# Four linear-attention layers on eight cores: the tokens cut 256, 384, 384, then 512s, the late units' keys computed first, and the late queries placed inside the start of the token loop

### Which function is being tuned?

```python
for i in range(4):
    q, k, v = x @ Wq[i] + bq[i], x @ Wk[i] + bk[i], x @ Wv[i] + bv[i]
    Q, K = elu(q) + 1, elu(k) + 1
    KV = sum over all tokens of K * v          # one number for each channel
    Ksum = sum over all tokens of K
    V = Q * KV * (1 / (Q * Ksum + 1e-6))
    a = gelu(gelu(V @ Wo[i] + bo[i]))
    x = layernorm(a + x) * ln1_s[i] + ln1_b[i]
    f = gelu(gelu(x @ W1[i] + b1[i]) @ W2[i] + b2[i])
    x = layernorm(f + x) * ln2_s[i] + ln2_b[i]
```

### Which lines change?

The tiles of layers 0 to 2 become 256, 384, 384 and six of 512. The keys of the last three units (k6, k7, k8, in layer 3 k6 to k8 after k5) are computed before their values, and their exponentials are kept in `hf`, `ga` and `f2`, which are idle then. The total of the keys is formed on its own; GpSimd computes the denominators of tiles 0 and 1 from it, and VectorE inverts those of tile 0, while the remaining value products run. Query 6 joins the projection, query 7 runs at the start of the prologue, and query 8 runs in two halves on both sides of tile 0's transposes. The exponentials of queries 7 and 8 move into turn 3 of ScalarE. Products with Wo, and the first two of the hidden layer in each turn, run all their high terms before the low ones. VectorE inverts, instead of computing whole values, ahead of tile 0's norm, and forms `x_l` before the last quotient. In turn 0, both halves of tile 2's value are computed, and the steps of tile 1's attention come later.

```diff
-TILES = ((0, T // 2),) + tuple((t * T - T // 2, T) for t in range(1, NT)) + ((N - T // 2, T // 2),)
+FIRST_TILES = (256, 384, 384)
+TILES = tuple((sum(FIRST_TILES[:t]), w) for t, w in enumerate(FIRST_TILES)) + tuple((t * T, T) for t in range(2, NT))
...
+        def after_keys(L):
+            if L == LAYERS - 1:
+                return [("k", 5, 4), ("k", 6, 0), ("k", 7, 2), ("k", 8, 6), ("v", 5, 4), ("v", 6, 0), ("v", 7, 2), ("v", 8, 6)]
+            return [("k", 6, 4), ("k", 7, 0), ("k", 8, 2), ("v", 6, 6), ("q", 6, 4), ("v", 7, 0), ("v", 8, 2), ("q", 7, 6), ("q", 8, 2)]
...
+            if not in_ring(L, kind, u):
+                return (hf, ga, f2)[ahead(L)[-3:].index(u)], None
...
-            return {0: (1, 3, 7), 1: (2, 5, 7)}.get(j, (0, 4, 6))
+            at = (3, 5, 9) if j == 0 else (0, 4, 6)
...
+        EXPONENTIALS_TURN, EXPONENTIALS_AFTER = 3, 3
+        QUERIES_IN = {3: 6, 4: 7, 5: 8}
...                                                        # GpSimd
+            def denominators(L, v):
+                pool.wait_ge(s["ksum_s"], L + 1)
+                pool.wait_ge(s["q_done"], g_of(L, v) + 1)
+                for c in range(KC):
+                    pool.tensor_scalar(room_of_v(v)[:, c, 0:w], Q[:, c, a:a + w], tot[:, c:c + 1], 1e-6, ALU.mult, ALU.add).then_inc(s["den_s"], 1)
...                                                        # ScalarE
             def prologue(L):
-                late = fill(L)
-                if late:
-                    queries(L, late[0])
-                    negatives(L, "q", late[1])
-                    exponentials(L, "q", late[1])
                 v_high(L, 0, 0)
                 v_high(L, 0, 1)
...
+                for u in late(L)[:1]:
+                    negatives(L, "q", u)
                 gelus_a(L, 0)
...
+                    if (j, n) == (EXPONENTIALS_TURN, EXPONENTIALS_AFTER):
+                        for u in late(L):
+                            exponentials(L, "q", u)
...                                                        # TensorE
             def prologue(L):
-                for u in fill(L):
-                    product_of(L, "q", u)
...
+                if late(L):
+                    product_a(L, 0)
+                    product_of(L, "q", last, range(1))
+                    tokens_a(L, 0)
+                    product_of(L, "q", last, range(1, KC))
                 else:
-                    pe.wait_ge(s["evac_b"], g_of(L, 0))
-                    keep_busy(pe, ps, 6, ident, 40)
-                product_a(L, 0)
-                keep_busy(pe, ps, 6, ident, 9)
-                tokens_a(L, 0)
-                keep_busy(pe, ps, 6, ident, 20)
+                    product_a(L, 0)
+                    keep_busy(pe, ps, 0, ident, 9)
+                    tokens_a(L, 0)
+                keep_busy(pe, ps, 0, ident, 20)
                 channels_a(L, 0)
...
+                def first_products():
+                    pe.wait_ge(s["xh_s"], g + 1)
+                    for n in range(R_BANK):
+                        if ffn:
+                            pe.wait_ge(s["h_s"], g * FC + n + 1 - R_BANK)
+                        high_terms(n)
+                    pe.wait_ge(s["x_l_s"], KC * (g + 1))
+                    for n in range(R_BANK):
+                        low_terms(n)
...                                                        # VectorE
+            def project_ahead(L):
...
+                key_sum(L, 6)
+                key_sum(L, 7)
+                value_sum(L, 6)
+                key_sum(L, 8)
+                key_total(L)
+                inverse(L, 0, 0)
+                inverse(L, 0, 1)
+                value_sum(L, 7)
+                value_sum(L, 8)
+                value_total(L)
...
             def prologue(L):
-                value(L, 0, 0)
-                value(L, 0, 1)
-                value(L, 1, 0)
+                quotient(L, 0, 0)
+                quotient(L, 0, 1)
+                inverse(L, 1, 0)
+                quotient(L, 1, 0)
                 sum_a(L, 0)
                 measure_a(L, 0)
-                denominator(L, 1, 1)
                 norm_a(L, 0)
+                inverse(L, 1, 1)
+                rest_a(L, 0)
                 quotient(L, 1, 1)
-                rest_a(L, 0)
```

More of the change, by code:

```diff
@@ L420, in units, with ahead, late @@
             return TILES if L < LAYERS - 1 else LAST_UNITS
+        def ahead(L):
+            return (6, 7, 8) if L < LAYERS - 1 else (5, 6, 7, 8)
         def beside(L):
             return range(6) if L < LAYERS - 1 else range(len(WINDOW_TILES))
-        def fill(L):
-            return range(6, NL) if L < LAYERS - 1 else range(0)
+        def late(L):
+            return (7, 8) if L < LAYERS - 1 else ()
         def g_of(L, t):
@@ L501, in parts, with attention_steps, gelus_after, deviation_at @@
             return [t if 0 <= t < n else None for t in (j + 2, j + 1, j, j - 1)]
-        def attention_steps(j):
-            return {0: (1, 3, 7), 1: (2, 5, 7)}.get(j, (0, 4, 6))
-        def last_norm_steps(j):
+        def attention_steps(L, j):
+            if j + 1 == len(tiles(L)):
+                return {}
+            at = (3, 5, 9) if j == 0 else (0, 4, 6)
+            return {(n, step): j + 1 for n, step in zip(at, ("product", "tokens", "channels"))}
+        def gelus_after(j):
+            return 4 if j == 0 else 1
+        def deviation_at(j):
+            return 6 if j == 0 else 4
+        def last_norm_steps(L, j):
             return (4, 9, 5) if j == END else (1, 6, 2)
         def values_in(L, j):
[L513 to L519, removed]
+            if j + 2 >= len(tiles(L)):
+                return []
+            return [(j + 2, 0, 6), (j + 2, 1, 7)] if j == 0 else [(j + 2, 0, 3), (j + 2, 1, 7)]
+        EXPONENTIALS_TURN, EXPONENTIALS_AFTER = 3, 3
+        QUERIES_IN = {3: 6, 4: 7, 5: 8}
         def value_before(L, v):
@@ L589, in turn @@
                 for n in range(FC):
-                    if n == last_norm_steps(j)[2] and norm is not None:
+                    if n == last_norm_steps(L, j)[2] and norm is not None:
                         norm_b(L, norm)
-                    if n == {0: 5, 1: 5}.get(j, 4) and attn is not None:
+                    if n == deviation_at(j) and attn is not None:
                         norm_a(L, attn)
@@ L686, in project @@
                     queries(L, u)
+                if u == END:
+                    rest_of_weights(L, 6)
+                    if late(L):
+                        queries(L, ahead(L)[0])
+                    rest_of_weights(L, 7)
+                    gelu_table()
             def v_high(L, v, c):
@@ L718, in prologue @@
             def prologue(L):
-                late = fill(L)
-                if late:
-                    queries(L, late[0])
-                    negatives(L, "q", late[1])
-                    exponentials(L, "q", late[1])
                 v_high(L, 0, 0)
                 v_high(L, 0, 1)
[L726 to L729, removed]
+                for u in late(L)[:1]:
+                    negatives(L, "q", u)
                 gelus_a(L, 0)
-                if late:
-                    positives(L, late[1])
-                    positives(L, late[2])
+                for u in late(L)[:1]:
+                    positives(L, u)
+                v_high(L, 1, 0)
+                for u in late(L)[1:]:
+                    negatives(L, "q", u)
+                    positives(L, u)
                 evac_norm_a(L, 0)
-                v_high(L, 1, 0)
                 v_high(L, 1, 1)
@@ L755, in turn @@
                     hidden(n)
-                    if n == {0: 1, 1: 3}.get(j, 1) and attn is not None:
+                    if n == gelus_after(j) and attn is not None:
                         gelus_a(L, attn)
@@ L810, in product_of @@
                 else:
-                    for c in range(KC):
+                    for c in chunks:
                         into(L, "q", u, W_Q, c, False).then_inc(s["q_mm"], 1)
@@ L820, in project @@
                     channels_b(L - 1, END)
-                product_of(L, "v", u)
+                if u not in ahead(L):
+                    product_of(L, "v", u)
                 if u in beside(L):
@@ L825, in project @@
                     tokens_b(L - 1, END)
+                if u == END:
+                    for kind, v, _ in after_keys(L):
+                        if kind == "v" or (kind == "q" and v not in late(L)):
+                            product_of(L, kind, v)
             def product_a(L, t):
@@ L832, in product_a @@
                 for c in range(KC):
-                    products(pe, ps[:, 4 + c, 0:w], [(*wpair(W_O, k, D, c), v_h[:, k, 0:w], v_l[:, k, 0:w]) for k in range(KC)],
-                             between=(lambda: pe.wait_ge(s["v_l_s"], KC * (g + 1))) if c == 0 else None).then_inc(s["wo_mm"], 1)
+                    for k in range(KC):
+                        wh, wl = wpair(W_O, k, D, c)
```

(89 more changed lines are left out.)

101 lines of the change are left out of this document (51 added, 50 removed).

### Where does the old version spend its time?

How to read it: one execution, slowest core, us unless ns; L and a number is a source line. 1 busy time by engine, 2 the same in 40 slices (tenths; PEclk the granted TensorE clock), 3 DMA queues, 4 the chain that set the end, 5 groups by cost and what they waited for, 6 DMA issues and landing times. The chain is left out here.

```text
span 1517.6 us, 23923 instructions; the slowest of 8 cores (1509.5 to 1517.6 us)
## 1 busy us (share of the span) xinstructions
PE 1387.5 (91%) x7339; PEld 1172.8 (77%) x7339; DVE 948.5 (63%) x1801; ACT 916.2 (60%) x1524; POOL 705.3 (46%) x539
## 2 busy tenths in 40 slices
PE   6897899999997999999987999998969799998897
PEld 6776788888876788888776788887768798776697
DVE  5557688763666788753667778745562577667431
ACT  1685566666885665665885556657735676746221
POOL 2542455645533456555424565555524485323521
PEclk9998999999998999999999999999989899998899
DMA  7110000000020000000110000000040243220000
GB/s 217 49 61 10 1 1 1 1 1 1 22 63 1 1 1 2 1 1 1 53 32 1 1 1 1 1 0 8 22 137 1 65 147 116 99 112 5 1 1 15
DMA packets 16082, 47.59 MB, mean 31 GB/s; under 512 B 1220, under 2 KB 7244, under 8 KB 13144
## 3 DMA queue, kind: packets, MB, share of 16 engines
q1 hardware_dynamic: 15960, 46.07, 10.0%
HBM read 45.52 MB, written 0.55 MB: 30 GB/s over the span
## 5 line engine op out<-in xcount | busy, mean ns | idle before, releaser
L595 POOL TENSOR_TENSOR h_l<-hf,h_h 128x512 fp32r<-128x512 f32 (+2 forms) x232 | 281.0, 1220 | 218.9 <-ACT h_h L750 218.4
L121 PE MATMUL ps<-x_h,whi 128*128 128x512 f32 (+2 forms) x824 | 309.9, 381 | 13.5 <-ACT h_h L750 4.5
L747 ACT ACTIVATE hf<-ps,prm 128x512 f32<-128x512 f32 (+2 forms) x232 | 148.2, 639 | 279.1 <-PE ps L126 199.5
L122 PE MATMUL ps<-x_h,wlo 128*128 128x512 f32 (+2 forms) x824 | 300.4, 369 | 0.0
L126 PE MATMUL ps<-x_l,whi 128*128 128x512 f32 (+2 forms) x824 | 240.5, 373 | 25.3 <-DVE x_l L1043 19.4
L126 PEld LDWEIGHTS ps<-x_l,whi 128*128 128x128 f32 x824 | 149.5, 191 | 58.1 <-issue 31.9
L121 PEld LDWEIGHTS ps<-x_h,whi 128*128 128x128 f32 x824 | 157.2, 191 | 47.8 <-issue 22.9
L122 PEld LDWEIGHTS ps<-x_h,wlo 128*128 128x128 f32 x824 | 157.4, 191 | 23.3
L887 PE MATMUL ps<-h_h,whi 128*128 128x512 f32 (+2 forms) x464 | 170.1, 371 | 0.0
L888 PE MATMUL ps<-h_h,wlo 128*128 128x512 f32 (+2 forms) x464 | 168.5, 368 | 0.0
L1017 DVE RECIPROCAL V<-V 128x512 f32<-128x512 f32 (+2 forms) x50 | 146.1, 2921 | 5.2
(11 more groups left out here) (333 smaller groups left out, 3043.3 us busy)
## 6 DMA issues: line engine op xcount, KB each, us to landing
xcur<-in_wmoe SPq DMA_DIRECT2D x9, 1024.0 KB, 6.1
stage_b<-in_wl SPq DMA_DIRECT2D x16, 320.0 KB, 3.0
wide<-in_wmoe SPq DMA_DIRECT2D x5, 1024.0 KB, 5.0
xt<-in_x SPq DMA_DIRECT2D x8, 512.0 KB, 7.2
stage_b<-in_wl SPq DMA_DIRECT2D x16, 256.0 KB, 2.7
xcur<-in_wf SPq DMA_DIRECT2D x4, 1024.0 KB, 7.4
wide<-in_wmod SPq DMA_DIRECT2D x2, 1536.0 KB, 14.4
stage_a<-in_wl SPq DMA_DIRECT2D x4, 768.0 KB, 5.6
```

The costliest lines, as they stand in the source:

```text
L121: pe.matmul(out, wh, mh, start=start and i == 0, stop=False)
L122: pe.matmul(out, wl, mh, start=False, stop=False)
L595: pool.tensor_tensor(h_l[:, n % R_HH, 0:w], hf[:, n % R_HF, 0:w], h_h[:, n % R_HH, 0:w].bitcast(F32), ALU.subtract).then_inc(s["h_l_s"], 1)
L747: act.activation(hf[:, n % R_HF, 0:w], ps[:, n % R_BANK, 0:w], ACT.Gelu_apprx_tanh, bias=vec(L, "b1", n))
```

### How long did it take before?

| | |
|---|---|
| median of 3 runs | 1518.83 us (1518.18 to 1518.93) |
| span of the profiled execution, slowest core | 1517.6 us (cores 1509.5 to 1517.6) |
| TensorE busy (matmul) | 1387.5 us, 91% |
| VectorE busy | 948.5 us, 63% |
| ScalarE busy | 916.2 us, 60% |
| GpSimd busy | 705.3 us, 46% |
| reciprocals on VectorE (50 of them, line 1017) | 146.1 us, 2921 ns each |
| first products waiting for the low part of their input (line 126 on line 1043) | 19.4 us in 8 waits, the longest 4.2 |
| products waiting for the high part of V (line 121 on line 693) | 15.1 us in 7 waits, the longest 2.7 |

### What did the forecast say?

TensorE, nearly dense away from layer seams, was taken as the bound, so only its dead time could be won; 31 + 4 + 5 - 9 = 31 us gave 1488 us, 8 times in 10 between 1474 and 1504.

### Did it help?

The edit saved 3.0% of the run time.

| | before | after |
|---|---|---|
| median, beside each other | 1518.88 us | 1473.24 us (1472.62 to 1475.17) |
| ratio | | 0.9702, 95% interval 0.9687 to 0.9716 |
| span of the profiled execution | 1517.6 us | 1471.1 us (cores 1462.9 to 1471.1) |
| median granted clock of the two dies | 0.971, 0.968 | 0.987, 0.988 |

The kernel is 3.0% faster, 45.6 us, against 31 us forecast; the time lies 0.8 us under the range. The ratio compares fast executions; one of the kernel before, at 1636 us, ran in a slower state of the chip and is left out. From the page of the kernel after: span, and busy time of TensorE.

What follows compares the result with a forecast made beforehand.

Steps and rivals of the forecast that it cites:

- The seam between the last value product and tile 0's hidden layer: Layers 0 to 2: 8 us of dead time and 2 to 3 us of clock won, 10.5 us each, 31 us.
- 5.6 us of query products: Seam of a layer: query products laid into TensorE's gaps, with about 6 us staying dead.
- The cost of the new widths and of the moved exponentials: Smaller first units on ScalarE, 512-wide last tile, two table loads in turn 3: 3 us a layer lost, 9 us.
- The forecast's way to a slower time: Projection starves TensorE, turn 3 stalls behind exponentials; each layer loses more than its 12 us: 1526 us; chance of slower 0.04.
- Turns 0 and 1: The stretch behind the seam, idle 4.8 us at clock 0.93: 1.5 us won each layer, 4 us in all.
- Layer 3: It gets the early inverses without late queries: 5 us won.

### Why the forecast had the direction right and fell short in size

The forecast was 31 us, from 1518.8 to 1488 us; 45.6 us were measured, and 1473.2 us lies just under its range of 1474 to 1504. Its terms, one by one:

**The seam between the last value product and tile 0's hidden layer: right, slightly oversized.** It was put at 10.5 us in each of layers 0 to 2, 8 of waits and 2 to 3 of clock. In layer 1 the stretch from the first product with V to the first that needs x_l (the low part of the hidden layer's input) won 8.2 us for equal work, and the wait for V itself fell by 0.7 us: 9 us. The waits came out about as forecast (for V 1.30 us where 1 was said, for x_l 0.26 where 1 was said). This is the main cause of the measured gain, about 27 of the 46.5 us between the two traced executions, over three layers: the chain of VectorE from the last value product to x_l is shorter. From the end of that product to the first product that needs x_l it was 25.9 us, with 7.0 us of query products in it, and is 16.0 us, with 5.6 us of them.

Of the parts of this chain, one has a run of its own: with tile 0's two reciprocals (3.36 us) put back behind the total of the values the kernel took 1486.3 us, 11 us more by its ratio. The rest is read from traces: between tile 0's norm and x_l VectorE takes 3.4 us instead of 7.0, as a reciprocal is 384 wide instead of 512 (0.8 us less), a quotient of 0.75 us has moved behind x_l, and two differences take 0.88 us instead of 2.89. These last 2.0 us were not in the forecast.

The forecast also said that 5.6 us of query products are laid into the gaps. Query 7, half of them, stood ahead of V's products in the old kernel too, and only query 8, 2.8 us, is new in the gaps behind V. So more dead time stays than the forecast had: between query 7 and tile 1's first product with V (435.60 to 453.00 us) TensorE idles for 4.0 us and runs 3.4 us of unread transposes, 7.4 us where about 6 were forecast, out of about 14 before. With both queries computed ahead of the last value product, and the places they left filled with unread transposes, the new kernel took 1489.0 us, 15 us more. That shows that the late queries belong behind the last value product, where the old kernel had 7.0 us of queries already.

**The cost of the new widths and of the moved exponentials: this step failed.** The forecast took off 3 us a layer, 9 us in all, for short first units on ScalarE, for the 512-wide last tile and for two table loads in turn 3. None of it shows. With the old tiles (256, seven of 512, 256) and everything else new the kernel took 1487.3 us, so in the new order the widths are a gain of 14 us. Three parts of that gain stand in the traces of layer 1; no run separates them. The last turn, 512 wide instead of 256, waits 1.35 us instead of 2.71: half the width costs ScalarE 0.48 us instead of 0.69 per activation and GpSimd 0.81 instead of 1.35 per difference, a fixed part that the forecast had seen in the narrow first units but not in the narrow last turn that goes away. Query 8 is 512 wide instead of 256, so each of its halves lays 1.4 us instead of 0.7 us of real work into the seam. And the reciprocals beside tile 0 take 2.54 us instead of 3.35 us, which shortens the waits for x_l (0.26 against 0.79 us) and for tile 1's sum (1.94 against 2.63 us). No run puts the exponentials back, but the trace leaves little room for a cost: with two table loads they hold ScalarE for 4.6 us in turn 3, TensorE's timeline shows no wait in that stretch, and the turn takes 28.58 us, those behind it 28.60 to 28.64 with some 0.45 us more of transposes. The projection did not get worse either: its listed waits, apart from V's, fell from 2.66 to 1.52 us. Two of the four before, 1.2 us, had been for GpSimd's low part of the unit's input; both are gone.

The forecast's way to a slower time did not come about. Its premise, that projection keeps ScalarE and VectorE nearly as long as TensorE, fits ScalarE only: from 390 to 450 us of the old kernel TensorE was busy for 57.8 us, ScalarE for 50.4 and VectorE for 39.2.

**Turns 0 and 1: put at 1.5 us a layer, and not shown by themselves; the turns as a whole won more.** In layer 1 the idle time of turns 0 and 1 hardly moved, 4.8 us before and 4.7 after, and turn 2, now 384 wide, has a new wait of 1.5 us. What the turns won there, 4.4 us, lies elsewhere and was not in the sum: 1.3 us of waits in the last turn, and 1.9 us over four dense 512-wide turns, which took 28.8 to 29.3 us each and now take 28.6 (some 0.45 us of it are four transposes that now fall outside). The waits for the low part of V (0.29 and 0.26 us) are gone there, now that the products with Wo run all their high terms first; no run separates the rest.

**Layer 3: put at 5 us, about 1.3 us came.** Its projection takes 64.5 us, as before (64.1 us), and what lies behind its first V product is 1.7 us shorter. One early reciprocal of two serves there too, but the keys-first order brought a new wait, 2.77 us for GpSimd's low part of unit 7. Timeline of TensorE after, layer 3:

```profile
1046.33 0.70 PE L127 MATMUL ps<-h_l,whi 128*128 128x512 f32 x2 [2.77 <-POOL h_l L589]
...
1066.65 0.39 PE L883 MATMUL ps<-v_h,whi 128*128 128x320 f32 x1 [2.30 <-ACT v_h L740]
```

**Was it the clock?** In part, and as a consequence. In the old kernel the granted clock was 0.81 in the seam and 0.95 in turn 0. With nothing but 48 more unread transposes in two waits of each of layers 0 to 2 (34 in layer 3) it read 1.00 in both, and the kernel took 0.9945 (0.9929 to 0.9960) of its time, 8.4 us less. So about that much of what the old seams and the turns behind them cost was clock and not chain. The new kernel has these waits shortened and reads 1.00 in the seam and 0.91 in turn 0; how much of the 8.4 us it gets, no run shows. Removing the 29 unread transposes that it keeps in each of three layers cost 2.3 us, not clear of the runs' spread, and 0.3 us in layer 1. The clock alone can't explain 45.6 us.

**The sum again.** By the marks in the two traces, for equal work, the 46.5 us between the spans are 27 us in the three seams with their waits for V (31 forecast), 15 us in the turns of layers 0 to 2 (6.5, 4.4 and 4.1; 4 forecast), 3 us in their projections (nothing forecast) and 1.3 us in layer 3 and behind it (5 forecast). The cost of 9 us shows in none of them. So the sum fell short for the cost that was taken off, for the turns and for the projections, and two terms that were too large hid part of that.

The effects do not add: 15, 11 and 14 us for three undone parts, and the new widths in the old order give 3 us, not 14. The old order has three halves of values on VectorE in turn 1. Cut to 384 columns, that turn leaves VectorE too little time, and waits of 1.48 us for x_l and 1.02 us for the low part of V, with two smaller ones, stand in turns 1 to 3 that the old kernel did not have.

### What carries over to other kernels?

Where two stages meet over a total, find the last product that the total needs, and move behind it all work that doesn't need it, and ahead of it each slow step that needs only part of the total: here 5.6 us of products and 3.4 us of reciprocals in such places were worth 15 and 11 us over the layers (the old kernel had its late queries there already). A narrow tile is best put where another engine's chain is the bound and has to be short (the first), not where instructions with a fixed cost must feed TensorE (the last turn); and a change of widths has to be judged together with the order, as one and the same cut gave 3 us in one order and 14 us in the other. Before two table loads or a short unit are counted as a cost, look whether the engine that bounds the stage waits for them at all.

### What did the runs show of the hardware that was not expected?

Filling two waits with transposes that nobody reads made the old kernel 8.4 us faster, though it already had 38 such transposes in each of the seams of layers 0 to 2: the granted clock went from 0.81 to 1.00 in the seam and from 0.95 to 1.00 behind it. In the new kernel, taking the unread transposes out lowered the clock in the seam from 1.00 to 0.90 and cost 0.3 us in layer 1. The wait behind the slowed products shrank from 1.21 to 0.71 us: here a lower clock cost little where the products it slowed had a wait behind them.

Two 256-wide differences on VectorE took 2.89 us while GpSimd was writing another buffer, and 0.88 us when it was not. Other kernels repeat it: 2.93 us beside GpSimd's 512-wide differences in the old kernel with the filled waits, 1.55 us beside 384-wide ones in the old kernel with the new tiles, and 0.88 us away from them in the new kernel with the late reciprocals. No run moves GpSimd's work alone, so the link is an observation.
